# A product-key attention kernel: a fourth set of table rows fetched by plain DMAs instead of a GpSimd gather

### What is the reference?

```python
def reference(x, adj, ...):
    x = x + gat(layernorm(x), adj, W, a)             # 8 batches of 1024 tokens, 128 wide
    x = x + ffn(layernorm(x), ...)
    return x

def ffn(x, Wq_pk, pk_keys, Wq, keys_table, values_table, Wo):
    q = (x @ Wq).reshape(b, n, HEADS, DIM) * DIM ** (-0.5)          # 8 heads
    kv_scores, indices = _pk(x, Wq_pk, pk_keys)                     # 16 rows of 16384 for each token and head
    ind = indices + offsets[None, None, :, None]
    k = jnp.einsum('bnhk,bnhkd->bnhd', kv_scores, keys_table[ind])
    v = jnp.einsum('bnhk,bnhkd->bnhd', kv_scores, values_table[ind])
    sim = jnp.einsum('bihd,bjhd->bhij', q, k)
    attn = softmax(where(causal, sim, neg))
    out = jnp.einsum('bhij,bjhd->bhid', attn, v)
    return out.transpose(0, 2, 1, 3).reshape(b, n, HEADS * DIM) @ Wo
```

### What does the change do?

A fourth set is fetched row by row. SyncE's units become 2, 5 and 7; unit 0 stays with ScalarE, which now fetches its 128 rows in units 1 to 5 (26, 26, 26, 25, 25) instead of 1 to 7. In its units 6 and 7 ScalarE fetches 16 rows each of unit 2's set, of which SyncE fetches the other 96. So SyncE fetches 96 + 128 + 128 = 352 rows a head instead of 256, ScalarE 128 + 32 = 160 instead of 128, and GpSimd issues 124 gathers instead of 125. For the second head SyncE fetches unit 0's set too. Part of SyncE's loops is written out.

```diff
-FAR = (3, 7)
+FAR = (2, 5, 7)
 NEAR = 0
-NEAR_ROWS = (0, 20, 20, 20, 20, 16, 16, 16)
+NEAR_ROWS = (0, 26, 26, 26, 25, 25, 0, 0)
+HELPED = 0
+HELP_ROWS = (0, 0, 0, 0, 0, 0, 16, 16)
+SP_ROWS = (P - sum(HELP_ROWS),) + (P,) * (len(FAR) - 1) + (P,)
 SETS = FAR + (NEAR,)
...
             def far_begin(n, i):
-                sp.wait_ge(idx_ready, n * UNITS + FAR[i] + 1)
+                sp.wait_ge(idx_ready, n * UNITS + SETS[i] + 1)
...
             def far_fetch(n, i):
                 sp.wait_ge(far_row_dma[i], n * 16)
                 sp.sem_inc(sp_mark, 1)
-                sp.wait_ge(rows_summed, (n - 1) * UNITS + FAR[i] + 1)
-                sp.sem_inc(sp_mark, 1)
-                for q in range(0, P, LOADED):
+                if not (isinstance(n, int) and n == 1):
+                    sp.wait_ge(rows_summed, (n - 1) * UNITS + SETS[i] + 1)
+                    sp.sem_inc(sp_mark, 1)
+                for q in range(0, SP_ROWS[i], LOADED):
...
             load(1)
+            far_begin(1, last_set + 1)
             far_begin(1, 0)
-            with sp.Fori(1, HEADS) as h:
+            far_fetch(1, last_set + 1)
+            far_sets(1, range(len(FAR)))
+            with sp.Fori(2, HEADS, 2) as h:
                 far_sets(h, range(len(FAR)))
+                far_sets(h + 1, range(len(FAR)))
             with sp.Fori(0, BATCH - 2) as b:
                 load(b + 2)
                 turn(b)
-                with sp.Fori(1, HEADS) as h:
+                for h in range(1, HEADS):
                     far_sets((b + 1) * HEADS + h, range(len(FAR)))
             turn(BATCH - 2)
-            with sp.Fori(1, HEADS - 1) as h:
-                far_sets((BATCH - 1) * HEADS + h, range(len(FAR)))
+            with sp.Fori((BATCH - 1) * HEADS + 1, BATCH * HEADS - 1) as n:
+                far_sets(n, range(len(FAR)))
...
+            def help_fetch(n, part):
+                if sum(HELP_ROWS[:part]) == 0:
+                    act.wait_ge(far_row_dma[HELPED], n * 16)
+                    act.sem_inc(act_mark, 1)
+                    act.wait_ge(rows_summed, (n - 1) * UNITS + FAR[HELPED] + 1)
+                    act.sem_inc(act_mark, 1)
+                q = SP_ROWS[HELPED] + sum(HELP_ROWS[:part])
+                _, at = nc.values_load_multi_w_load_instructions(
+                    far_row[0:1, HELPED, q:q + HELP_ROWS[part]], engines=[mybir.EngineType.Activation],
...
+                for j in range(HELP_ROWS[part]):
+                    act.dma_start(far[q + j:q + j + 1, HELPED, :].bitcast(U8), table_bytes[bass.ds(at[j], KV_BYTES)]) \
+                        .then_inc(far_dma[HELPED], 16)
...
-                    if ahead and t == 1:
+                    if ahead and t == 1 and not first:
                         near_begin(n + 1)
...
-                    if ahead and t >= 1:
+                    if ahead and t >= 1 and not first and NEAR_ROWS[t]:
                         near_fetch(n + 1, t)
+                    if ahead and HELP_ROWS[t]:
+                        help_fetch(n + 1, t)
```

More of the change, by code:

```diff
@@ L479, in near_fetch @@
                         .then_inc(far_dma[near], 16)
+            def help_fetch(n, part):
[7 more added lines that the diff above has]
+                    far_row[0:1, HELPED, q:q + HELP_ROWS[part]], engines=[mybir.EngineType.Activation],
+                    min_val=0, max_val=(HEADS * NUM_KV - 1) * KV_BYTES,
+                    skip_runtime_bounds_check_because="made of two positions below 128 and a head below 8")
+                for j in range(HELP_ROWS[part]):
+                    act.dma_start(far[q + j:q + j + 1, HELPED, :].bitcast(U8), table_bytes[bass.ds(at[j], KV_BYTES)]) \
+                        .then_inc(far_dma[HELPED], 16)
             act.wait_ge(aux_mm, 1)
```

### What does the profiler show before the change?

How to read it: one execution, slowest core, us unless ns; L and a number is a source line. 1 busy time by engine, 2 the same in 40 slices (tenths; PEclk the granted TensorE clock), 3 DMA queues, 4 the chain that set the end, 5 groups by cost and what they waited for, 6 DMA issues and landing times.

```text
span 10174.0 us, 173608 instructions
## 1 busy us (share of the span) xinstructions
PE 5451.5 (54%) x23108; PEld 4275.9 (42%) x23108; DVE 6961.9 (68%) x42780; ACT 2996.8 (29%) x9770; POOL 7621.3 (75%) x8020
## 2 busy tenths in 40 slices
PE   5655555555555555555555555555555555555455
PEld 3544444444444444444444444444444444433343
DVE  7766676666666667666676666766667676666663
ACT  3322232322322223223232232322323222222222
POOL 5677777777777777777777777777777777777776
PEclk7777777777777777777777777777777777777777
DMA  3333333333333333333333333333333333333333
GB/s 110 96 108 108 108 112 108 108 108 108 112 108 108 108 108 112 108 107 108 108 112 108 108 108 108 112 108 108 108 110 110 108 108 108 108 110 108 108 108 99
DMA packets 481292, 1099.21 MB, mean 108 GB/s; under 512 B 180865, under 2 KB 222721, under 8 KB 479969
## 3 DMA queue, kind: packets, MB, share of 16 engines
q0 software_dynamic: 384144, 1049.48, 35.5%
q1 hardware_dynamic: 70752, 31.47, 1.2%
q10 hardware_dynamic: 25200, 8.33, 0.4%
HBM read 1084.36 MB, written 4.19 MB: 107 GB/s over the span
## 4 chain that ended last, share of the span: by engine, by line
POOL 73%; issue 24%; PE 1%; DVE 1%; ACTq 0%; POOLq 0%; DMA 0%; ACT 0%; SPq 0%; DVEq 0%
POOL ring L342 73%; ACTq L478 0%; PE ps_o L704 0%; PE ps_w L651 0%; DMA wo<-in_Wo 0%; POOLq L357 0%; DVE hot L993 0%; POOLq L355 0%; PE ps_p L695 0%; PE ps_s L676 0%; PE ps_p L590 0%; DMA ring<-in_table,idx 0%; ACTq L473 0%; PE ps_s L728 0%; PE ps_v L629 0%
## 5 line engine op out<-in xcount | busy, mean ns | idle before, releaser
L342 POOL DMA_INDIRECT ring<-in_table,idx x8003 | 7619.8, 952 | 2526.2 <-issue 2440.7
L651 PE MATMUL ps_w<-ring,diag 128*128 128x256 f32 x8192 | 2915.0, 533 | 3883.7 <-DMA ring<-in_table,idx 3883.7
L651 PEld LDWEIGHTS ps_w<-ring,diag 128*128 128x128 f32 x8192 | 2249.1, 282 | 4445.3 <-issue 3882.3
L993 DVE SCALAR_TENSOR_TENSOR hot<-rank,posf,cand 128x54 f32<-128x54 f32 x8192 | 1656.4, 269 | 0.3
L912 DVE TENSOR_SCALAR ps_v<-ring,wgt 128x256 f32<-128x256 f32 x512 | 248.4, 485 | 1829.8 <-DMA ring<-in_table,idx 1829.7
L915 DVE SCALAR_TENSOR_TENSOR ps_v<-ring,wgt,ps_v 128x256 f32<-128x256 f32 x3072 | 1475.0, 480 | 19.7
L432 ACT ACTIVATE diag<-ident,wgt 128x128 f32<-128x128 f32 x4096 | 1253.6, 396 | 1.9 <-PE ps_w L651 1.9
L441 ACT ACTIVATE prob<-ps_s,nmax 128x128 f32<-128x128 f32 (+7 forms) x512 | 378.1, 738 | 2286.3 <-issue 1767.0
L449 ACT COPY probT<-ps_p 128x512 f32<-128x512 f32 (+3 forms) x768 | 343.1, 481 | 2227.8 <-PE ps_p L695 2220.2
L926 DVE TENSOR_TENSOR kv<-part,ps_w 128x256 f32<-128x256 f32 x512 | 215.6, 421 | 806.8 <-PE ps_w L651 471.4
L704 PE MATMUL ps_o<-probT,kv 128*128 128x128 f32 x4608 | 643.9, 286 | 52.6 <-ACT probT L449 48.9
(11 more groups left out here) (119 smaller groups left out, 7070.9 us busy)
## 6 DMA issues: line engine op xcount, KB each, us to landing
far<-in_table SPq DMA_DIRECT2D x16128, 1.0 KB
far<-in_table ACTq DMA_DIRECT2D x8064, 1.0 KB
ring<-in_table,idx POOLq DMA_INDIRECT x8003
xin<-in_x SPq DMA_DIRECT2D x8, 512.0 KB
mask<-in_adj SPq DMA_DIRECT2D x1, 4096.0 KB, 14.4
out_x<-acc SPq DMA_DIRECT2D x64, 64.0 KB
far_row<-far_at SPq DMA_DIRECT2D x126, 0.5 KB, 2.0
far_row<-far_at ACTq DMA_DIRECT2D x63, 0.5 KB
```

The lines of the kernel that those rows point to most:

```text
L342: pool.indirect_dma_start(out=ring[:, t % RING, k, :], out_offset=None, in_=table, in_offset=bass.IndirectOffsetOnAxis(ap=idx[:, t, k:k + ...
L651: ins = nc.tensor.matmul(pw_ps, diag[:, k, :], ring[:, t % RING, k, :], start=(k == 0), stop=(k == PE_ROWS - 1))
L993: c = step(nc.vector.scalar_tensor_tensor(out=hot[:, k, :], in0=rank[:], scalar=posf[:, k:k + 1], in1=cand[:, 1, :], op0=ALU.is_equal, op1 ...
```

### What were the times without the change?

| what | value |
|---|---|
| time, median of 3 runs | 10159.65 us (10158.23 to 10160.2) |
| profiled execution, its own time | 10175.77 us |
| profiled execution, span | 10174.0 us |
| GpSimd busy | 7621.3 us (75%), 8020 instructions |
| VectorE busy | 6961.9 us (68%) |
| TensorE busy, matmuls | 5451.5 us (54%) |
| ScalarE busy | 2996.8 us (29%) |
| single-row DMAs into `far` by SyncE | 16128 |
| single-row DMAs into `far` by ScalarE | 8064 |
| mean busy share of the 16 DMA engines | about 38% |

### What was predicted before the run?

GpSimd's gathers were taken to bound the kernel: 63 fewer at 1.255 us save 79 us, so 10159.65 - 79 = 10081 us, with SyncE's added work fitting and ScalarE's nearly all hidden. The range was 10072 to 10115 us.

### What happened to the run time?

New time over old: 1.0077, so slower.

The changed kernel takes 10235.12 us (median of 8 runs, 10229.52 to 10246.68), the kernel before beside it 10159.92 us (8 runs): ratio 1.0077, 95% interval 1.0066 to 1.0088. It is 75 us slower, and 154 us above the forecast.

The account below looks back on a forecast made before the run.

Parts of the forecast that it names:

- GpSimd's gathers set the end: GpSimd in mid kernel: 510 gathers in 640 us without idling over 0.3 us, 1.255 us each; 73% of the chain.
- one fewer in 63 heads is worth 79 us: GpSimd's gathers: 8003 fall to 7940, on the path, 63 x 1.255 = 79 us gained.
- a microsecond or two: Second head: GpSimd may already be held up by others, which could keep this much of the gain.
- SyncE's 141 us a head: SyncE's row fetching: 352 x 0.376 + 3 x 3 = 141 us, against 156 us for 124 gathers.
- ScalarE gets late by about 10 us a head: ScalarE's issuing at 0.31 us a row: pieces of 26 and 25 rows make five units 2 to 3 us longer.
- nearly all of it is hidden: ScalarE's lateness toward TensorE and VectorE: VectorE's waits and four units of ring before GpSimd should hide nearly all.
- VectorE waits 27 us a head for rows: VectorE in mid kernel: 25 waits for gathered rows, 107 us in all, 107 / 4 = 27 us a head.
- the strongest way to a loss: SyncE at 0.44 us a row: a head takes 164 us, kernel about 10500 us; slower by over 0.2% had chance 0.04.

### Why was the prediction wrong?

The prediction was 10081 us; the time was 10235 us.

The main cause is the slow register loads of ScalarE. With its five pieces cut at 28, 28, 24, 24 and 24 rows instead of 26, 26, 26, 25 and 25, so that every load starts at a multiple of 16 bytes, and nothing else altered, the changed kernel takes 0.9907 of the time of the kernel before instead of 1.0077.

*That GpSimd's gathers set the end, at 1.255 us each, and one fewer in 63 heads is worth 79 us: right where ScalarE keeps up, and lost elsewhere in the changed kernel.* With those aligned starts it took 10091.17 us beside 10186.28 us for the kernel before, 95 us less. Between the profiled executions of the two it is 82 us: 79 us for the 63 gathers and 15 us for shorter waits of GpSimd for VectorE's sums near the start (29.6 to 14.2 us), less 3 us of a longer first wait and 9 us because a gather took 953.2 ns and not 952.1. The shorter waits come probably from SyncE's fetching of unit 0's set for the second head (no run took that part alone); the forecast had expected to lose a microsecond or two there.

*That SyncE's 141 us a head fit into GpSimd's 156 with 15 us to spare: right.* Its pieces of 128 and 96 rows take 48.4 and 36.0 us in the changed kernel, it waits 846.5 us in all for VectorE's choices, 13 us a head, and it is 0% of the chain.

*That ScalarE gets late by about 10 us a head: this step failed, on its cost.* The sum had the rows alone. Their price held (26 rows in 8.1 to 8.7 us), and five units with 5 to 9 rows more each do add 10 us; in units 6 and 7 the 16 rows of unit 2's set only take the place of 16 rows of unit 0's. The load of the addresses into registers stood at nothing. Three of the five loads for unit 0 now start at bytes 104, 312 and 412, not multiples of 16, and take 5.74, 5.57 and 5.50 us, where a load of the kernel before takes 1.2 to 1.45 us and one of 26 registers at an aligned start 2.1 us. They add up to 2.13 + 5.74 + 2.11 + 5.57 + 5.50 = 21.1 us, the two for unit 2's set to 2.4 us, together 23.5 us a head instead of 9.4. So ScalarE's fetching grew by about 10 + 14 = 24 us a head.

*That nearly all of it is hidden, as VectorE waits 27 us a head for rows: this failed too.* The exponential of the unit waits behind the fetching, TensorE's transposes wait for the exponential, and with TensorE's work in strict order the scores behind them wait too. VectorE can't start its next unit, the sums that free a place in the ring come late, and GpSimd stalls. It sat idle 2619.9 us ahead of its gathers; less 7940 x 0.305 us of the usual gap and 58 us before the first one, 140 us are left, against 2526.2 - 8003 x 0.305 - 56 = 29 us before. From 1410 to 8870 us it is 0.5 to 2 us in most heads, 2.8 to 4.2 us in some, and 6 to 14 us once in a batch, at the projection, which the kernel before hides; before and after that stretch it is nearly nothing.

TensorE makes the lateness larger. After a wait of 7.70 us for the exponential it ran at a granted clock of 0.50 (1.2 GHz) and took 4.5 us for work that took 2.9 us at a granted clock of 1.00 in the kernel before. Seven groups of its matmuls between one exponential and the next (the transposes of the exponential and of the summed keys, the attention outputs, the scores and their mask, the similarities and the query product) are busy 3377 us over the kernel against 2518 us, 13 us a head more. With aligned starts they are busy 2596 us. With seven pieces, no slow load and the same 0.9907 they are busy 3013 us, so some of this is hidden where the loads are short. That the lower clock adds to the loss is argued from these rows; no run held the clock and changed the loads.

The slow loads don't do it alone. Measured as ratios to the kernel before:

| | ScalarE's loads for unit 0 all aligned | three of five unaligned |
|---|---|---|
| three sets, no help | 1 (seven pieces) | 1.0013 |
| four sets, ScalarE helps with 32 rows | 0.9907 | 1.0077 |

ScalarE's loop hides about 12 us more a head, from slow loads or from the rows added, but not both. The 24 us are still under the 27 us a head that the forecast took for slack, so that bound was wrong as well. Two reasons are argued from the waits, and no run took either alone: with the 13 us that TensorE lost the loop is 37 us a head longer; and 27 us is an average over units, while fetching that falls between two steps of one unit can't be hidden in another once the loop has no lead left.

*That the strongest way to a loss is SyncE falling behind, at 10500 us:* it didn't happen. The engine that fell behind is ScalarE.

The two profiled spans differ by 40 us (10214.1 and 10174.0): 111 us of pauses less 79 us of gathers make 32, 7 us more come from 953.0 ns instead of 952.1 for each gather, and 2 us from the first wait. What stays open are the 19 us by which the timed runs (10235) are above the profiled one (10216).

### What carries over to other kernels?

A load of several registers from on-chip memory has a price that depends on its start address (2.1 or 5.7 us for 26 registers here): cut a list of addresses at multiples of four 32-bit words. When rows are moved from one engine to another, price all that the receiving engine has to run for them, register loads too, and look at what stands behind it in its own order of work. A long "issue" ahead of an instruction is the sign: look up the rows of the lines in between before taking it for slack.

### What did the runs show of the hardware?

A load of registers from SBUF by ScalarE's sequencer, in mid kernel, over all the kernels that ran:

| registers | start, bytes | us |
|---|---|---|
| 16 | 320, 384, 448 | 1.2 |
| 20 | 0, 80, 160, 240 | 1.44 |
| 24 | 224, 320, 416 | 1.67 |
| 25 | 0 | 1.93 |
| 26 | 0, 208, 304 | 2.1 |
| 28 | 0, 112 | 1.92 to 2.07 |
| 25 | 100, 312, 412 | 5.5 to 5.6 |
| 26 | 104, 200, 408 | 5.7 to 5.8 |

At an aligned start 24 registers cost 1.67 / 24 = 0.07 us each, and the one or two registers behind the last full group of four add 0.22 to 0.26 us each (25 and 26 against 24), so that 26 take as long as 28 or longer; at an unaligned start all cost 5.74 / 26 = 0.22 us. The Trainium skill, "Runtime: NRT & Kernel Launch", section "Instruction fetch mechanics", gives about 200 ns a register, even in bulk, for register loads; it speaks of loads from HBM that the runtime puts in, while those here read SBUF. The unaligned loads here come near that figure (0.22 us), the aligned ones are three times quicker. The Trainium skill, "SBUF — State Buffer", section "Specifications (TRN2)", says that SBUF has lines of 16 bytes. The break between fast and slow starts lies at the same 16 bytes here (104, 200, 312 and 408 are multiples of 8, and slow), but no run shows that these lines are the reason.

TensorE's granted clock was 0.50 for 4.5 us of work that followed a wait of 7.70 us, and 1.00 for the same work where 5.4 us of matmuls had just run. Over the kernel a 128 x 128 transpose took 413 ns in the changed kernel, where waits ahead of these transposes add up to 3929 us, and 280 ns in the kernel before, where they add up to 209 us.

A gather of one row for each of 128 tokens kept GpSimd busy for 950 to 953 ns in the mean of an execution. On 7940 gathers these 3 ns are 25 us, a third of the 79 us that 63 gathers are worth.
